# Five late loads of a three-layer macaron kernel move from SP's queue to ACT's, with a new order of steps

## The chip, the cores and the metric

The kernel runs on all 8 cores of one Trainium2 chip, two cores for each of the four batches, with no exchange between them. The metric is the device time of the slowest core in microseconds (us), median over runs. Engines: PE (TensorE), DVE (VectorE), ACT (ScalarE), POOL (GpSimd), SP (SyncE). "PEld" is PE's weight load; SPq and ACTq are the sequencers that issue DMAs and waits.

## The reference, cut to what matters

`x` is 4 x 1024 x 128 in float32. Three layers follow each other:

```
x = x + 0.5 * ffn(layernorm(x))     # layer 0
x = x + attn(layernorm(x))          # layer 1, 16 heads of 8, 4 key/value heads, ALiBi, no mask
x = x + 0.5 * ffn(layernorm(x))     # layer 2, same weights as layer 0

ffn(x): h = rms(x); q, k = rms per head of h@wq, h@wk; v = h@wv
        x = x + causal attention(q, k, v) @ wo      (16 heads of 8)
        xf = rms(x); wts = top 2 of 4 of softmax(xf @ gate)
        x + sum over e of wts[e] * expert_e(xf)     (gelu, silu-gated, three gelus, two gelus)
```

## The kernel before, in words

Each core computes half of one batch's query tiles in the last layer and all of its batch's 8 tiles of 128 tokens before that. A layer is cut into *prep* chunks of two tiles (`PREP`), attention *units* (`UNITS`: query tiles against key tiles, for each of 4 head groups), and *done* chunks (`DONE`: output projection and, in layers 0 and 2, the experts).

**A prep chunk** (steps `p_...`): `p_stats` (DVE, POOL) and `p_norm` (DVE) normalise, `p_turn` transposes on PE and copies on ACT to `hT`, `p_qk` and `p_v` project on PE and are evacuated by ACT. `p_square` (POOL, L1459), `p_sum` (PE L942, DVE L1237 and L1238), `p_root` (ACT, a square root, L1067) and `p_spread` (PE L835, DVE L1244) make the per-head norm. `p_split` cuts each number into three bf16 parts in `PARTS` (ACT L1083, POOL L1467). `p_store` (SP, L1511) is six DMAs per chunk, from `PARTS` in SBUF to `scratch_parts` in HBM, 768 KB together, and `stack` (SP, L1529) is four DMAs that read them back, heads side by side, into the stacks `KS` and `QS`. The stacks hold 48 rows made from data and 16 further rows (`EXTRA`) per half, which carry the mask, the ALiBi terms and the row maxima. Those further rows are loaded once for each of the two stacks in turn: `keys00, rows00, keys01, rows01` for stack 0 (layers 0 and 2), `keys10, rows10, keys11, rows11` for stack 1 (layer 1), each 256 KB onto 16 partitions.

**A unit and head group**: `max` (PE L855 and, on the diagonal, L858; DVE reduces, L1146), `split` (POOL L1429 to L1432), `turn` (PE L868, DVE L1173, SP writes the maxima into the stack, L1542), `score` (PE L878, ACT takes the exponential, L1029), `values` (PE L899), `evac` (ACT L1037), `out` (PE L835, DVE).

**A done chunk** (steps `m_...`): output projection, norm, routing (`m_rexp`, ACT L1100), the experts' matmuls (PE L1000) with Gelu or tanh on ACT (L1114, L1112), `m_down` (PE L1010, DVE L1356 to L1361).

**The loads.** SP issues them all at the start (L1501), in the order of `LOADS`: the first tiles of x, `w_early` (wq, wk, wv; 192 KB), the small ones, the other x, the four for stack 0, then `w_late` (all other weights; 2050 KB) and the four for stack 1 (1024 KB together). `w_late` has one DVE step behind it (L1252), which scales part of it; output projections, experts and layer 1 wait for that. Nothing before layer 1 reads stack 1. All DMAs of the kernel go through SP's one queue, so also the first `p_store`.

**The order of the steps** on every engine is made before the launch, by `plan()`. It runs through time with one cost for each part of a step; whenever an engine is free it takes, of the steps whose needs are met, the one with the highest value: the longest path from it to the end, plus `URGENCY` of its kind, `PREP_URGENCY` or `DONE_URGENCY` of its layer, less `RELUCTANCE` if ACT would have to load another table (`TABLE`: exp, gelu, sqrt) and less `SWITCH_RELUCTANCE` if PE would go to or from `values`. A DMA counts as landed after `LANDING`, whatever else is in the queues; for a `p_store` that is 2.4 us after the 0.65 us of its issue. The engines then run these fixed orders, each step behind semaphore waits. ACT's table loads are put in automatically, ahead of the instruction that needs the table.

Of the kernel before, what the change touches and what calls it, by code (L numbers as in the profile page):

```python
# [57 lines left out]
HROWS = 64  # L58
# [225 lines left out]
def gelus(l, c):  # L284
# [4 lines left out]
    "keys00", "rows00", "keys01", "rows01", "w_late", "keys10", "rows10", "keys11", "rows11"]  # L289

URGENCY = {'diag': -203.4,
           'draw': -165.6,
           'evac': -107.4,
           'load': 41.4,
           'm_ao': 49.8,
           'm_aturn': 125.9,
           'm_down': 21.6,
           'm_gate': 10.4,
           'm_gelu': -1.3,
           'm_logits': -38.5,  # L300
           'm_norm': 68.2,
           'm_out': 62.9,
           'm_rexp': 95.8,
           'm_rms': 30.3,
           'm_route': -97.8,
           'm_silu': 4.8,
           'm_square': 182.9,
           'm_u': 33.1,
           'm_x': 77.0,
           'm_yturn': 53.2,  # L310
           'max': -1.2,
           'ones': -104.6,
           'out': 23.5,
           'p_norm': 137.3,
           'p_qk': 10.0,
           'p_root': -171.5,
           'p_split': -212.8,
           'p_spread': 65.3,
           'p_square': -130.0,
           'p_stats': 64.4,  # L320
           'p_store': 114.8,
           'p_sum': 38.7,
           'p_turn': 39.9,
           'p_v': 14.5,
           'rescale': -149.5,
           'score': 33.4,
           'split': 71.7,
           'stack': -152.8,
           'turn': -1.6,
           'values': -10.7,  # L330
           'w_early': 36.8,
           'w_late': -91.7}
# [4 lines left out]
RELUCTANCE = 36.0  # L337
PREP_URGENCY = [130.6, 95.8, 9.0]
DONE_URGENCY = [48.1, -51.3, -2.4]
SWITCH_RELUCTANCE = 8.3  # L340
# [3 lines left out]
           ("load", "keys01"): 7.0, ("load", "rows01"): 8.0, ("load", "w_late"): 18.0, ("load", "keys10"): 20.0,  # L344
           ("load", "rows10"): 21.0, ("load", "keys11"): 22.0, ("load", "rows11"): 23.0, ("p_store",): 2.4, ("stack",): 2.5}
# [15 lines left out]
def all_steps():  # L361
# [7 lines left out]
    for i, name in enumerate(LOADS):  # L369
        step(("load", name), ("d", 0.5, []))  # L370
    step(("draw",), ("g", 4.5, []))
    step(("ones",), ("v", 0.8, []))
    step(("w_early",), ("v", 0.4, [("d", ("load", n)) for n in ("vectors", "w_early")]))
    step(("w_late",), ("v", 0.97, [("d", ("load", n)) for n in ("vectors", "w_late")]))
# [4 lines left out]
    for i, (l, u, g) in enumerate(SEQ):  # L379
# [4 lines left out]
        for s in maxes:  # L384
# [3 lines left out]
            ps = sorted(ps) + [("d", ("load", f"{k}{l % 2}{e}")) for e in range(2) for k in ("keys", "rows")]  # L388
# [133 lines left out]
def plan():  # L522
# [154 lines left out]
def macaron_kernel(nc, x, weights, vectors, head_of, key_rows, query_rows, out):  # L677
    ctx = ExitStack()
    with ctx:
# [83 lines left out]
        for name in LOADS:  # L763
            sm["d_" + name] = sem("d_" + name)
# [54 lines left out]
        with nc.Block() as block:  # L819
# [195 lines left out]
            def _(act):  # L1015
# [5 lines left out]
                for s in order["s"]:  # L1021
                    if s[0] == "score":
# [464 lines left out]
            def _(sp):  # L1487
                for s in order["d"]:
                    if s[0] == "load":
                        extra = [slice(HROWS * e + EXTRA, HROWS * (e + 1)) for e in range(2)]  # L1490
                        halves = {f"x{c}": slice(lo, lo + n) for c, (lo, n) in enumerate(PREP[0])}
                        to, source = {
                            "vectors": lambda n: (VEC[:, :], vectors), "heads": lambda n: (headsum[:, :], head_of),
# [111 lines left out]
```

## Time and profile before

| | |
|---|---|
| median of 3 runs | 616.17 us (614.53 to 618.31) |
| the profiled execution, its own time | 618.75 us |
| its span on the slowest core (core 4) | 617.0 us |
| spans of the 8 cores | 607.4 to 617.0 us |
| data moved by DMA | 23.99 MB |

The profiled execution lies 2.6 us above the median. All times of rows are microseconds from the start of the span of core 4 unless a row says ns. A row of the timeline is start, duration, engine, line, operation, tiles, count and, in brackets, the idle time before it with what ended it. A row of the chain of waits is start, duration, what. "To landing" is from a DMA's issue to the arrival of its last data.

### The profile page before, as it was taken

What the parts mean: (1) busy time and instruction counts of PE and PEld (TensorE: products, weight loads), DVE (VectorE), ACT (ScalarE), POOL (GpSimd) and SP (SyncE); (2) the same over time, 40 slices, a digit from 0 to 9 for tenths busy, and PEclk for the clock granted to TensorE, in tenths of its full rate; (3) what the DMA queues carried; (4) which work ended last, traced back from release to release, by engine and by line L of the source; (5) the groups of instructions that cost most, each with busy time, mean ns of one, the idle gap of its engine ahead of it and who ended that gap; (6) DMA issues with size and microseconds to landing.
All of it is one profiled execution on the core that took longest, in us unless ns stands there. A gap on an engine that the chain in (4) does not pass through costs nothing.

```text
span 617.0 us, 12718 instructions; the slowest of 8 cores (607.4 to 617.0 us)
## 1 busy us (share of the span) xinstructions
PE 562.1 (91%) x4854; PEld 282.9 (46%) x4854; DVE 433.0 (70%) x1080; ACT 410.1 (66%) x766; POOL 146.9 (24%) x407
## 2 busy tenths in 40 slices
PE   3629999999999999999978999999999999999976
PEld 2417445657544544354312232244334545656755
DVE  4317697685999486886569899987796657296433
ACT  2213657857675877688864677679878978838633
POOL 7223342141413022110301011032203224411110
PEclk9555599989999997999988899999999999999998
DMA  8953220012120002100210000001220110300000
GB/s 128 215 131 105 77 78 2 1 36 70 38 71 3 1 2 57 49 2 1 67 38 2 2 2 2 2 3 33 81 62 4 41 40 3 80 2 2 12 5 5
DMA packets 26077, 23.99 MB, mean 39 GB/s; under 512 B 5728, under 2 KB 23424, under 8 KB 25728
## 3 DMA queue, kind: packets, MB, share of 16 engines
q1 hardware_dynamic: 26016, 23.18, 14.9%
q8 instruction: 38, 0.62, 0.4%
q14 instruction: 23, 0.19, 0.1%
HBM read 13.84 MB, written 8.91 MB: 37 GB/s over the span
## 4 chain that ended last, share of the span: by engine, by line
PE 66%; DVE 18%; DMA 6%; ACT 4%; POOL 2%; issue 2%; SPq 2%; POOLq 0%; DVEq 0%; ACTq 0%
PE PS L878 16%; PE PS L899 16%; DVE NM L1146 13%; PE PS L855 9%; PE PS L1000 9%; PE PS L835 4%; PE PS L858 3%; PE PS L1010 3%; DMA QS<-scratch_parts 3%; DMA scratch_parts<-PARTS 2%; ACT EXPS L1029 2%; PE PS L922 2%; PE PS L868 1%; PE PS L942 1%; DVE WS L1360 1%
## 5 line engine op out<-in xcount | busy, mean ns | idle before, releaser
L1146 DVE TENSOR_REDUCE NM<-PS 128x1 f32<-128x512 f32 (+1 forms) x544 | 314.3, 632 | 78.5 <-PE PS L855 42.8
L1029 ACT ACTIVATE EXPS<-PS 128x512 f32<-128x512 f32 x496 | 279.2, 599 | 95.9 <-PE PS L878 91.7
L878 PE MATMUL PS<-QS,KS 64*128 64x256 bf16 (+2 forms) x992 | 193.1, 280 | 7.7 <-DVE NM L1146 3.7
L855 PE MATMUL PS<-KS,QS 64*128 64x512 bf16 (+1 forms) x544 | 160.6, 382 | 18.4 <-DMA QS<-scratch_parts 15.6
L899 PE MATMUL PS<-EXPS,V 128*32 128x256 f32 (+2 forms) x1984 | 159.5, 398 | 1.8 <-ACT EXPS L1029 1.7
L878 PEld LDWEIGHTS PS<-QS,KS 64*128 64x128 bf16 x992 | 62.5, 94 | 147.8 <-issue 56.1
L855 PEld LDWEIGHTS PS<-KS,QS 64*128 64x128 bf16 x544 | 44.1, 97 | 45.2 <-issue 20.7
L899 PEld LDWEIGHTS PS<-EXPS,V 128*32 128x32 f32 x1984 | 40.9, 109 | 48.9 <-issue 35.4
L1000 PE MATMUL PS<-HID,W 128*128 128x256 f32 (+1 forms) x266 | 61.5, 374 | 0.8 <-ACT HID L1114 0.8
L1429 POOL CAST CT<-NM 128x8 bf16<-128x8 f32 (+2 forms) x44 | 8.5, 192 | 198.5 <-DVE NM L1157 98.9
L1415 POOL TENSOR_SCALAR_AFFINE_SELECT EXPS<-EXPS 128x512 f32<-128x512 f32 x48 | 30.7, 641 | 102.9 <-ACT EXPS L1029 96.5
L858 PE MATMUL PS<-negrows,rowsel 64*128 64x128 bf16 x384 | 50.3, 237 | 0.0
L1000 PEld LDWEIGHTS PS<-HID,W 128*128 128x128 f32 x266 | 44.8, 199 | 11.2 <-issue 4.7
L858 PEld LDWEIGHTS PS<-negrows,rowsel 64*128 64x128 bf16 x384 | 36.5, 105 | 12.1 <-issue 1.7
L1037 ACT ACTIVATE OT<-PS 128x256 f32<-128x256 f32 (+2 forms) x44 | 17.8, 407 | 27.3 <-PE PS L899 27.1
L1467 POOL TENSOR_TENSOR SQ<-QK,PARTS 128x256 f32<-128x256 f32 (+1 forms) x24 | 15.0, 630 | 52.3 <-ACT PARTS L1083 52.2
L1114 ACT ACTIVATE HID<-PS 128x512 f32<-128x512 f32 (+2 forms) x42 | 19.3, 505 | 11.8 <-PE PS L1000 11.5
L1029 ACT ACT_TABLE_LOAD x19 | 24.4, 1283 | 0.3
L1010 PE MATMUL PS<-W,HID 128*128 128x96 f32 x192 | 23.3, 278 | 0.5 <-ACT HID L1114 0.5
L1010 PEld LDWEIGHTS PS<-W,HID 128*128 128x128 f32 x192 | 22.0, 192 | 2.2 <-issue 1.3
L1173 DVE COPY CTS<-PS 24x256 bf16<-24x256 bf16 (+3 forms) x44 | 12.6, 286 | 14.2 <-PE PS L868 13.5
L835 PE MATMUL PS<-ident,OT 128*128 128x128 f32 x96 | 19.8, 299 | 1.2 <-ACT OT L1037 0.7
(116 smaller groups left out, 456.0 us busy)
## 6 DMA issues: line engine op xcount, KB each, us to landing
KS<-scratch_parts SPq DMA_DIRECT2D x24, 192.0 KB
scratch_parts<-PARTS SPq DMA_DIRECT2D x20, 192.0 KB, 2.1
QS<-scratch_parts SPq DMA_DIRECT2D x16, 192.0 KB
scratch_parts<-PARTS SPq DMA_DIRECT2D x20, 128.0 KB, 2.0
W<-weights SPq DMA_DIRECT2D x1, 2050.0 KB, 17.4
scratch_parts<-PARTS SPq DMA_DIRECT2D x24, 64.0 KB, 1.7
KS<-key_rows SPq DMA_DIRECT2D x4, 256.0 KB, 14.9
QS<-query_rows SPq DMA_DIRECT2D x4, 256.0 KB, 16.1
```

The lines of the kernel that those rows point to most:

```text
L835: last = pe.transpose(to[:, t * P:(t + 1) * P], source(t), ident[:, :])
L855: last = pe.matmul(to[:, 0:hi - lo], head_of_stack(QS, g, l, j, a, 1), head_of_stack(KS, g, l, j, lo // P, (hi - lo) // P), start=True, st ...
L858: last = pe.matmul(to[:, at - lo:at - lo + P], rowsel[rows_of(g), k, :], negrows[rows_of(g), k, :], start=False, stop=(k == 1))
L878: last = pe.matmul(to[:, k * n * P:(k + 1) * n * P], head_of_stack(KS, g, l, j + k, kt, 1), head_of_stack(QS, g, l, j + k, lo, n), start=T ...
L899: last = pe.matmul(to[32 * j:32 * j + 32, (lo - a0) * P:na * P], V[:, l % 2, kt, VW * h:VW * h + 32], exps(l, u, g, kt)[:, j, :], start=(k ...
L1000: last = pe.matmul(to[:, k * n:(k + 1) * n], wcol(name, at, at + P), rows, start=(i == 0), stop=(i == len(src) - 1))
L1010: last = pe.matmul(to[:, e * OUTW:(e + 1) * OUTW], hidden[:, k, t * P:(t + 1) * P], wcol(f"d{e}", k * D + KEEP0, (k + 1) * D), start=(k == ...
L1029: act.activation(exps(l, u, g, kt)[:, j:j + many, :], ring_bank(s, many * n).rearrange("p (j n) -> p j n", j=many), ACT.Exp).then_inc(sm[" ...
L1037: act.activation(OT[:, i % 2, 0:UNITS[l][u][1] * P], sums_bank(l, u, g), ACT.Copy).then_inc(sm["s_evac"], 1)
L1114: act.activation(m.RAW[name][:, :, 0:n], raw, ACT.Gelu).then_inc(sm["s_gelu"], 1)
L1146: dve.tensor_reduce(NM[:, i % 2, (lo - k0 * P) // BANK, a - a0, j:j + 1], ring_bank(s, hi - lo), AXX, ALU.max, negate=True).then_inc(sm["v ...
L1415: pool.affine_select(out=square, in_=square, compare_op=ALU.is_ge, fill=0.0, base=0, pattern=[[0, 4], [1, P]], channel_multiplier=-1).then ...
```

## The change

The five late loads leave `LOADS` and become steps of ACT, each with the need that `rows01`, the last of the first loads, has landed. ACT's program waits for that on the semaphore, once, and then issues the DMAs on its own queue, wherever the planner puts them between its other steps. In the planner such a step costs ACT 0.1 us and lands 16 or 20 us later. All urgencies, both reluctances and the layers' urgencies have other values, so the order of all steps is another one. No computing instruction is added or taken away, apart from the table loads, whose number follows from the order. The diff, cut (all 41 urgencies differ; five of them are shown):

```diff
--- before.py
+++ after.py
@@ -286,63 +286,64 @@
 
 
 LOADS = ["x0", "w_early", "vectors", "heads"] + [f"x{c}" for c in range(1, len(PREP[0]))] + [
-    "keys00", "rows00", "keys01", "rows01", "w_late", "keys10", "rows10", "keys11", "rows11"]
+LATE_LOADS = ["w_late", "keys10", "rows10", "keys11", "rows11"]
...
-           'load': 41.4,
...
-           'm_rexp': 95.8,
...
-           'p_qk': 10.0,
...
-           'p_root': -171.5,
...
-           'w_late': -91.7}
...
+           'load': -175.4,
...
+           'm_rexp': 356.5,
...
+           'p_qk': 424.1,
...
+           'p_root': -320.5,
...
+           'w_late': 27.7}
...
-RELUCTANCE = 36.0
-PREP_URGENCY = [130.6, 95.8, 9.0]
-DONE_URGENCY = [48.1, -51.3, -2.4]
-SWITCH_RELUCTANCE = 8.3
+RELUCTANCE = 71.6
+PREP_URGENCY = [144.1, 102.8, 27.2]
+DONE_URGENCY = [76.6, 45.8, 71.9]
+SWITCH_RELUCTANCE = 22.1
...
-           ("load", "keys01"): 7.0, ("load", "rows01"): 8.0, ("load", "w_late"): 18.0, ("load", "keys10"): 20.0,
-           ("load", "rows10"): 21.0, ("load", "keys11"): 22.0, ("load", "rows11"): 23.0, ("p_store",): 2.4, ("stack",): 2.5}
+           ("load", "keys01"): 7.0, ("load", "rows01"): 8.0, ("load", "w_late"): 16.0, ("load", "keys10"): 20.0,
+           ("load", "rows10"): 20.0, ("load", "keys11"): 20.0, ("load", "rows11"): 20.0, ("p_store",): 2.4, ("stack",): 2.5}
@@ -368,10 +369,12 @@
 
     for i, name in enumerate(LOADS):
         step(("load", name), ("d", 0.5, []))
+    for name in LATE_LOADS:
+        step(("load", name), ("s", 0.1, [("d", ("load", LOADS[-1]))]))
     step(("draw",), ("g", 4.5, []))
     step(("ones",), ("v", 0.8, []))
     step(("w_early",), ("v", 0.4, [("d", ("load", n)) for n in ("vectors", "w_early")]))
-    step(("w_late",), ("v", 0.97, [("d", ("load", n)) for n in ("vectors", "w_late")]))
+    step(("w_late",), ("v", 0.97, [("s" if n in LATE_LOADS else "d", ("load", n)) for n in ("vectors", "w_late")]))
     late = ("v", ("w_late",))
...
-            ps = sorted(ps) + [("d", ("load", f"{k}{l % 2}{e}")) for e in range(2) for k in ("keys", "rows")]
+            ps = sorted(ps) + [("s" if l % 2 else "d", ("load", f"{k}{l % 2}{e}")) for e in range(2) for k in ("keys", "rows")]
@@ -541,7 +544,7 @@
             users[d].append(op)
 
     def length(op):
-        if op[0] == "d":
+        if op[0] == "d" or op[1][0] == "load":
             return ops[op][0] + LANDING.get(op[1][:2], LANDING.get(op[1][:1], DMA_US))
...
@@ -754,13 +757,15 @@
         nth, counted = {}, {}
         for e in "tsvg":
             for s in order[e]:
+                if s[0] == "load":
+                    continue
                 name = SIGNALS.get((e, s[0]), OTHERS.get(e))
                 counted[name] = counted.get(name, 0) + 1
                 nth[e, s] = counted[name]
...
-        for name in LOADS:
+        for name in LOADS + LATE_LOADS:
...
+        def load_of(name):
+
+            extra = [slice(HROWS * e + EXTRA, HROWS * (e + 1)) for e in range(2)]
+            halves = {f"x{c}": slice(lo, lo + n) for c, (lo, n) in enumerate(PREP[0])}
+            to, source = {
+                "vectors": lambda n: (VEC[:, :], vectors), "heads": lambda n: (headsum[:, :], head_of),
+                "w_early": lambda n: (W[:, 0:WAT["gate"]], weights[:, 0:WAT["gate"]]),
+                "w_late": lambda n: (W[:, WAT["gate"]:], weights[:, WAT["gate"]:]),
+                **{f"keys{b}{e}": lambda n: (KS[extra[int(n[-1])], int(n[-2]), :], key_rows)
+                   for b in range(2) for e in range(2)},
+                **{f"rows{b}{e}": lambda n: (QS[extra[int(n[-1])], int(n[-2]), :], query_rows[int(n[-2]), int(n[-1])])
+                   for b in range(2) for e in range(2)},
+                **{k: lambda n: (x_tiles[:, halves[n]], x_source[:, halves[n]]) for k in halves}}[name](name)
+            return to, source
 
@@ -1019,7 +1039,11 @@
                     act.activation(to, src, ACT.Copy, scale=scale).then_inc(sm["s_work"], 1)
 
                 for s in order["s"]:
-                    if s[0] == "score":
+                    if s[0] == "load":
+                        act_waits.wait_ge("d_rows01", sm, 16)
+                        to, source = load_of(s[1])
+                        act.dma_start(to, source).then_inc(sm["d_" + s[1]], 16)
+                    elif s[0] == "score":
@@ -1487,17 +1511,7 @@
             def _(sp):
                 for s in order["d"]:
                     if s[0] == "load":
-                        extra = [slice(HROWS * e + EXTRA, HROWS * (e + 1)) for e in range(2)]
...
+                        to, source = load_of(s[1])
                         sp.dma_start(to, source).then_inc(sm["d_" + s[1]], 16)
```

## Rows read from the trace of the kernel before

**Rows 1.** The page: busy time, then the span in 40 slices of 15.4 us

```profile
PE 562.1 (91%) x4854; PEld 282.9 (46%) x4854; DVE 433.0 (70%) x1080; ACT 410.1 (66%) x766; POOL 146.9 (24%) x407
...
PE   3629999999999999999978999999999999999976
...
PEclk9555599989999997999988899999999999999998
DMA  8953220012120002100210000001220110300000
```

**Rows 2.** Windows: length, busy PE, PEld, DVE, ACT, POOL, clock, DMA share, GB/s

```profile
0.00:43.14 43.14, 15.20 (x56) 11.89 (x57) 11.65 (x41) 11.36 (x25) 19.51 (x49) 0.73 0.83 167
43.14:617.00 573.86, 546.92 (x4798) 271.02 (x4798) 421.35 (x1039) 398.77 (x741) 127.36 (x358) 0.95 0.10 29
300.00:350.00 50.00, 43.42 (x230) 10.64 (x233) 34.97 (x63) 29.51 (x56) 4.45 (x15) 0.86 0.10 29
600.00:617.00 17.00, 9.87 (x57) 8.76 (x57) 5.68 (x28) 5.41 (x11) 1.10 (x3) 0.80 0.02 4
```

**Rows 3.** The chain of waits, 0 to 70 us

```profile
16.62 0.64 ACT SQ L1067
...
21.69 0.91 SPq L1511
22.60 0.04 issue
22.64 11.82 DMA scratch_parts<-PARTS
34.48 0.83 SPq L1529
...
36.76 6.14 DMA QS<-scratch_parts
42.90 0.24 issue
43.14 0.40 PE PS L855 x2
```

**Rows 4.** The timeline of SP, 0 to 80 us: the DMA issues

```profile
6.14 0.42 SPq L1501 DMA_DIRECT2D W<-weights  x1
...
8.36 0.43 SPq L1501 DMA_DIRECT2D QS<-query_rows  x1
19.07 4.08 SPq L1511 DMA_DIRECT2D scratch_parts<-PARTS  x6
```

**Rows 5.** Landing of the issue at 5.7 us, rows01 (tile QS)

```profile
L1501 SPq DMA_DIRECT2D QS<-query_rows x1: 420/420/420, 5.7 to 5.7; - x1
...
DMA to landing us min/median/max: 11.6/11.6/11.6
```

**Rows 6.** Landing of the issue at 8.4 us, rows11 (tile QS)

```profile
L1501 SPq DMA_DIRECT2D QS<-query_rows x1: 430/430/430, 8.4 to 8.4; - x1
...
DMA to landing us min/median/max: 23.3/23.3/23.3
```

**Rows 7.** The page's DMA issues: count, size, median us to landing

```profile
scratch_parts<-PARTS SPq DMA_DIRECT2D x20, 192.0 KB, 2.1
```

**Rows 8.** The timeline of ACT, 12 to 22 us

```profile
14.25 0.39 ACT L1019 ACTIVATE V<-PS 128x256 f32<-128x256 f32 x1 [0.80 <-PE PS L930]
14.65 1.28 ACT L1067 ACT_TABLE_LOAD   x1
16.62 0.63 ACT L1067 ACTIVATE SQ<-ROOT 128x512 f32<-128x512 f32 x1 [0.68 <-DVE ROOT L1238]
```

**Rows 9.** The chain of waits over the whole span, its longest pieces

```profile
307.58 5.74 DMA QS<-scratch_parts
...
436.77 1.28 ACT L1067
```

**Rows 10.** The chain of waits, 596 to 617 us

```profile
605.76 1.28 ACT L1114
```

**Rows 11.** Landing of the issue at 0.8 us, x0, alone in the queue (tile X)

```profile
L1501 SPq DMA_DIRECT2D X<-x x1: 442/442/442, 0.8 to 0.8; - x1
...
DMA to landing us min/median/max: 2.5/2.5/2.5
```

More of the change, by code:

```diff
@@ L288 @@
 LOADS = ["x0", "w_early", "vectors", "heads"] + [f"x{c}" for c in range(1, len(PREP[0]))] + [
-    "keys00", "rows00", "keys01", "rows01", "w_late", "keys10", "rows10", "keys11", "rows11"]
-URGENCY = {'diag': -203.4,
-           'draw': -165.6,
-           'evac': -107.4,
-           'load': 41.4,
[L295 to L302, printed above, removed]
-           'm_rexp': 95.8,
[L304 to L314, printed above, removed]
-           'p_qk': 10.0,
-           'p_root': -171.5,
[L317 to L331, printed above, removed]
-           'w_late': -91.7}
@@ new lines @@
+    "keys00", "rows00", "keys01", "rows01"]
+LATE_LOADS = ["w_late", "keys10", "rows10", "keys11", "rows11"]
+URGENCY = {'diag': -269.1,
+           'draw': -36.7,
+           'evac': -288.6,
+           'load': -175.4,
+           'm_ao': 101.3,
+           'm_aturn': 178.1,
+           'm_down': 38.7,
+           'm_gate': -0.9,
+           'm_gelu': 22.5,
+           'm_logits': 59.1,
+           'm_norm': 120.6,
+           'm_out': -11.4,
+           'm_rexp': 356.5,
+           'm_rms': 151.6,
+           'm_route': -188.8,
+           'm_silu': 2.5,
+           'm_square': -80.5,
+           'm_u': 59.3,
+           'm_x': 47.9,
+           'm_yturn': 194.3,
+           'max': -8.3,
+           'ones': 175.3,
+           'out': 28.8,
+           'p_norm': 119.9,
+           'p_qk': 424.1,
+           'p_root': -320.5,
+           'p_split': -225.3,
+           'p_spread': 5.8,
+           'p_square': -41.1,
+           'p_stats': 36.7,
+           'p_store': 201.5,
+           'p_sum': -24.1,
+           'p_turn': -9.8,
+           'p_v': -3.3,
+           'rescale': -198.6,
+           'score': 24.0,
+           'split': 54.0,
+           'stack': -244.6,
+           'turn': 8.8,
+           'values': 6.1,
+           'w_early': -160.3,
+           'w_late': 27.7}
@@ L1489, in _ @@
                     if s[0] == "load":
-                        extra = [slice(HROWS * e + EXTRA, HROWS * (e + 1)) for e in range(2)]
-                        halves = {f"x{c}": slice(lo, lo + n) for c, (lo, n) in enumerate(PREP[0])}
-                        to, source = {
-                            "vectors": lambda n: (VEC[:, :], vectors), "heads": lambda n: (headsum[:, :], head_of),
-                            "w_early": lambda n: (W[:, 0:WAT["gate"]], weights[:, 0:WAT["gate"]]),
-                            "w_late": lambda n: (W[:, WAT["gate"]:], weights[:, WAT["gate"]:]),
-                            **{f"keys{b}{e}": lambda n: (KS[extra[int(n[-1])], int(n[-2]), :], key_rows)
-                               for b in range(2) for e in range(2)},
-                            **{f"rows{b}{e}": lambda n: (QS[extra[int(n[-1])], int(n[-2]), :], query_rows[int(n[-2]), int(n[-1])])
-                               for b in range(2) for e in range(2)},
-                            **{k: lambda n: (x_tiles[:, halves[n]], x_source[:, halves[n]]) for k in halves}}[s[1]](s[1])
+                        to, source = load_of(s[1])
                         sp.dma_start(to, source).then_inc(sm["d_" + s[1]], 16)
```

## The prediction

> **What bounds the kernel now.** I read the page's slices first. They show three regimes: PE is idle for most of the first 45 us while the DMA digit is 9, then PE is at 9 in all but a few slices to the end, with DVE 70% and ACT 66% busy over the span [rows 1]. The windows give the sizes: before 43.14 us PE is busy 15.2 us of 43.1 while the DMA engines are 83% busy; in the 573.9 us after it PE is busy 546.9 us, so idle for only 27.0 us, of which 6.6 us lie in 300 to 350 and 7.1 us behind 600 [rows 2]. So what the start loses reaches the end nearly one for one, and what a new order can win in the rest must come from those 27 us, or from PE time that is itself stretched by other engines.
>
> Then the chain of waits for the start. The square root of chunk 0 runs at 16.62 us. SP issues the six stores of its parts, the last at 22.64, and that one lands 11.82 us later. Only at 34.48 can the four reads into the stacks go out, the last at 36.76, and it lands after 6.14 us. The first `max` is at 43.14 [rows 3]. A store of 192 KB takes 2.1 us in the median of the kernel [rows 7]. So some 9.7 us of the 11.8 are a queue. The landings say whose: rows01, issued at 5.67, lands at 17.3 [rows 5], and rows11, the last late load, issued at 8.36, lands at 31.7 [rows 6]; the stores, issued from 19.07 to 23.15 [rows 4], stand behind it and are done 2.8 us later, at 34.46 [rows 3]. The late loads thus hold the queue for 31.7 - 17.3 = 14.4 us.
>
> **The five loads leave SP's queue.** SP's issues from 6.14 to 8.79 go away [rows 4]. SP is idle until 19.07, so this wins nothing by itself. x, the early weights and rows01 stood ahead of them, and their landing I leave as it is.
>
> **The five loads on ACT.** Where do they stand in ACT's order? In the planner rows01 is the eleventh load of 0.5 us with a landing of 8.0, so the late loads are ready at 13.5 us, and a step costs ACT 0.1. ACT's idle time is large there: the evacuation of V ends at 14.64, the square root starts at 16.62, released by DVE [rows 8]. A step that is ready beats one that isn't, whatever the urgencies, so I put all five ahead of `p_root` of chunk 0. On the chip ACT then stands at the wait until rows01 has landed, 17.3 us [rows 5], not 13.5. Behind it in line are the five issues, then the sqrt table, then the square root. The trace has no DMA issued by ACT. From below it is nothing. The nearest row is SP's same five issues, 8.79 - 6.14 = 2.65 us [rows 4], and I take it; twice that is the upper bound. The table load, 1.28 us, ran in idle time ahead of the root [rows 8]; now it follows the issues. The root starts at 17.3 + 2.65 + 1.28 = 21.2 instead of 16.62, 4.6 us late, and so does everything up to the stores: issued from 23.7 to 27.8 instead of 19.07 to 23.15. If the cover of the queue were gone, this would cost the full 4.6 us; today it is covered, since the stores only wait in the queue.
>
> **When do the stores land?** Lower bound: nothing of the late loads is in their way, and the last lands 2.1 us after its issue at 27.2, at 29.4 [rows 7]. Upper bound: the DMA engines have the same work in all, and the stores get their turn last. The late loads start later: ACT's issue at 17.3, and the first data of a DMA alone in the queue is there about 2.5 us after the issue [rows 11], of which I count 1.7 as idle engines; so 17.3 + 1.7 + 14.4 = 33.4, and the stores' 2.8 us make 36.2. The trace shows no two queues side by side. The two ends, 29.4 and 36.2, are equally near, since the stores have a queue of their own but the same engines; I take the middle, 32.6. The row in between is 34.46 today. From there to the first `max` is 43.14 - 34.46 = 8.7 us [rows 3], unchanged: first `max` at 41.3, with bounds 38.1 and 44.9. **That is -1.9 us, from -5.0 to +1.8.** What is late next is the stack read of 6.14 us, which nothing here shortens.
>
> **The late weights and stack 1.** The weights' DVE step stands some 16 us behind the issue in the planner, 29.6 us, and even the upper bound has the weights landed before 33.4. Their readers start near 99 us in layer 0; stack 1 is read by layer 1. Both are free; if DVE did come to L1252 before the landing, `max` reductions would wait behind it, up to 3.8 us, at a time when there is nothing to reduce yet. I count nothing.
>
> **The new order.** It is another list on all five engines, and the trace can only bound it. The one change that can be priced is the doubled reluctance against table loads: five of the 44 loads stand on the chain, 1.28 us each, the first at 436.77 and the last at 605.76 [rows 9, 10], 6.4 us together. I take half of that, -3.2. Upper end of the gain: all 6.4 and half of the idle 5.74 us at 307.58, where the stack of layer 1's last chunk lands late (its `p_qk` is now far more urgent) [rows 9]: -9.3. On the other side, one more stall of that size: +5.7. The choice is nearer to the gain because the stalls that are there have rows, and a new one has none.
>
> **The sum.** -1.9 - 3.2 = -5.1 on the profiled execution's 618.75, so 613.65. Against the median of the runs, 2.6 us lower, 616.17 - 5.1 = **611.1 us**. Ends: -5.0 - 9.3 = -14.3 gives 601.9, and +1.8 + 5.7 = +7.5 gives 623.7.
>
> **The rivals.**
> *The queues are as good as separate.* The stores land by 29.4, the first `max` is at 38.1: -5.0, with -3.2 from the order 608.0, and with the whole -9.3 it is 601.9. For it: only the queue explains 9.7 of the 11.8 us [rows 3, 7]. Against it: from 0 to 43 us the DMA engines are 83% busy and the bytes are the same [rows 2].
> *The stores come last.* ACT stands at its wait until 17.3, the root comes 4.6 us late, and the stores, on the same busy engines, land only when the late loads have: first `max` at 44.9, +1.8; without a gain of the order 616.17 + 1.8 = 618.0. It decides from the point where the late loads still run when the last store is issued (27.2), and they do (33.4). The Trainium skill bears on this, "DMA: Bandwidth & Descriptors". Its section "Issuing engines are not separate DMA queues" says that DMAs of several engines end up on the same 16 DMA engines and that issuing from more of them saves only the issue; "Queues, rings and completion order" has each engine take turns between its queues and adds that a completion increment lands only after all earlier writes of that engine, from other queues too. By the first the queue wins nothing and the price is that of this rival; turns between the queues alone would give the middle that I took. The trace has one queue, so it decides neither.
> *The order loses.* A stall like the one at 307.58 appears elsewhere, +5.7, and the start gives nothing or loses 1.8: 621.9 to 623.7.
> *It doesn't do what it says.* The loads land behind the square root in ACT's order; then it isn't late, the stores go out from 19.07 with the late loads just begun, and land in the same bounds less the 4.6 us below: -1.9 to -6: it ends as the first or second.
>
> **How the numbers follow.** My forecast, part of the gain at the start and part from the order: 0.45. Separate queues, with or without much from the order: 0.22. Stores last: 0.18. The order loses: 0.15. About 1% (6.2 us) is what a measurement of this kernel can tell from no change. Faster by over 1% is below 610.0: some two fifths of the forecast's share, four fifths of the second's and little of the third's, 0.38. Slower by over 1% is above 622.3: half of the last and a tenth of the third's, with what I can't name, 0.14. The rest, 0.48, is within 1%. The range 601 to 622 leaves out the last few us of both ends, about 2 in 10.
>
> **What would show it.** In the changed kernel's profile: five DMA issues on ACT's sequencer between 17 and 20 us; the sqrt table and L1067 right behind them, near 21 us; the stores issued from about 23.7, and the last one's landing between 29.4 and 36.2; the first L855 near 41; fewer table loads than 44, and fewer than five on the chain. I am wrong if the root isn't late, if the first `max` moves by more than 5 us either way, or if the time moves by more than 5 us while the first `max` stands still: then the order did it.

## The result, and the profile after

The changed kernel takes 624.68 us in the median of 4 runs (621.81 to 624.87), the kernel before 616.39 us beside it. The ratio on record is 1.0099, with a 95% interval from 1.0067 to 1.0131: slower by about 1%, some 6 us (the two medians stand 8.3 us apart), where I had forecast 611.1 and a range from 601 to 622. All ratios leave out slow executions (one die over 1% longer than the other at a lower clock, or the time over 1.5% above the fastest of the kernel), and since the new order itself spreads the cores by their clock, they rest on 6 of 12 executions in e8_order_only_again, 4 of 10 in e7_changed_filled_wait and 2 of 6 in e10_clean_new_filled, where the medians of all executions are 1.005, 1.001 and 0.997 of the kernel before. The profiled execution took 624.87 us; its slowest core is core 0.

I read the cores first. The view lists span and mean granted clock of each:

```profile
core 0: 623.0 us, clock 0.912
core 1: 604.7 us, clock 0.990
core 2: 617.4 us, clock 0.920
core 3: 613.3 us, clock 0.977
core 4: 602.6 us, clock 0.948
...
die 0 (median of its cores): 615.3 us, clock 0.949
die 1 (median of its cores): 610.1 us, clock 0.939
```

Before, the eight spans lay between 607.4 and 617.0. Now they lie between 602.6 and 623.0, and the long ones have the low clock. The mean of the eight is 612.3 us, against 613.0 before. So in this execution an average core lost nothing; the slowest did, and the metric is the slowest. (Over its four executions the changed kernel has a mean core of 614.2 us and a longest of 621.8; the executions of the kernel before beside the experiments, where the cores were listed too, have 612 to 613 and 617 to 619.)

Then the start, as in [rows 8]. The timeline of ACT, 14 to 24 us:

```profile
14.16 0.38 ACT L1039 ACTIVATE V<-PS 128x256 f32<-128x256 f32 x1 [0.80 <-PE PS L950]
17.23 0.39 ACTq L1045 DMA_DIRECT2D W<-weights  x1
...
18.59 1.70 ACTq L1045 DMA_DIRECT2D KS<-key_rows  x1
20.32 0.57 ACTq L1045 DMA_DIRECT2D QS<-query_rows  x1
20.92 1.28 ACT L1091 ACT_TABLE_LOAD   x1 [6.37 <-issue]
22.21 0.63 ACT L1091 ACTIVATE SQ<-ROOT 128x512 f32<-128x512 f32 x1
```

The five issues stand ahead of the root, from 17.23 to 20.89, and the table load behind them. The chain of waits, 20 to 50 us, answers to [rows 3]:

```profile
22.21 0.64 ACT SQ L1091
...
29.01 10.59 DMA scratch_parts<-PARTS
39.62 0.83 SPq L1543
...
41.90 6.54 DMA QS<-scratch_parts
48.44 0.24 issue
48.68 0.40 PE PS L875 x2
```

The stores went out 5.6 to 6.4 us later and took nearly as long as before, 10.59 us where 11.82 us stood. The first `max` starts at 48.68, not at 43.14. Two landings say why, that of W (issued at 17.2) and of the last late load (issued at 20.3), which answer to [rows 6]:

```profile
L1045 ACTq DMA_DIRECT2D W<-weights x1: 385/385/385, 17.2 to 17.2; - x1
...
DMA to landing us min/median/max: 13.2/13.2/13.2
...
L1045 ACTq DMA_DIRECT2D QS<-query_rows x1: 570/570/570, 20.3 to 20.3; - x1
...
DMA to landing us min/median/max: 17.3/17.3/17.3
```

The last late load lands at 20.3 + 17.3 = 37.6 instead of 31.7, and the stores still land behind it, at 39.6. The windows of the changed kernel say where the time went that the DMA engines had (length, busy PE, PEld, DVE, ACT, POOL, clock, DMA share, GB/s; the share can pass 1 where packets overlap):

```profile
15.00:20.00 5.00, 0.38 (x4) 0.28 (x3) 0.78 (x2) 0.00 (x0) 0.00 (x0) 0.61 0.17 52
20.00:25.00 5.00, 2.10 (x7) 1.93 (x8) 0.87 (x2) 2.69 (x4) 0.28 (x1) 0.50 1.00 282
...
48.68:623.00 574.32, 552.70 (x4798) 275.99 (x4798) 422.76 (x1039) 407.40 (x747) 126.12 (x358) 0.93 0.11 29
```

And the same stretch of the kernel before, core 4:

```profile
15.00:20.00 5.00, 3.43 (x16) 2.87 (x16) 1.65 (x4) 2.55 (x5) 0.88 (x2) 0.64 0.94 338
```

From 15 to 20 us the DMA engines were busy for 0.94 of the time before and are busy for 0.17 now. The gap is longer than the time between `rows01`'s landing (17.2) and the first data behind ACT's issue:

```profile
15.00:16.00 1.00, 0.38 (x4) 0.28 (x3) 0.55 (x2) 0.00 (x0) 0.00 (x0) 1.00 0.01 0
18.00:19.00 1.00, 0.00 (x0) 0.00 (x0) 0.00 (x0) 0.00 (x0) 0.00 (x0) 0.50 0.00 0
19.00:20.00 1.00, 0.00 (x0) 0.00 (x0) 0.00 (x0) 0.00 (x0) 0.00 (x0) 0.50 0.86 262
```

And what the two queues moved from 25 to 34 us, while the stores were already issued (packets, MB, share of 16 engines; q10 carries 3.15 MB in all, the five late loads; q1 is SP's):

```profile
q10 hardware_dynamic: 150, 1.44, 108.6%
q1 hardware_dynamic: 11, 0.01, 0.6%
```

So it is the data of the stores that waited, not only the news of their landing.

The window from 48.68 on closes the ledger. In the 574.32 us behind the first `max` PE is busy 552.70, so idle 21.62. Against [rows 2] that is 5.3 us less idle time and 5.8 us more busy time for the same 4,798 matmuls. With the 5.5 us of the start this is the whole difference of the spans: 5.5 - 5.3 + 5.8 = 6.0. More time for the same matmuls points to the clock. The windows from 75 to 100 us, of the changed kernel's core 0 and then its core 1:

```profile
75.00:100.00 25.00, 25.00 (x157) 9.89 (x159) 14.93 (x31) 9.81 (x22) 7.32 (x20) 0.50 0.23 64
...
75.00:100.00 25.00, 25.00 (x263) 11.72 (x261) 23.36 (x50) 16.59 (x36) 11.84 (x28) 1.00 0.22 66
```

Both have PE busy all the time. Core 0 gets 157 matmuls done at clock 0.50 (1.2 GHz), core 1 gets 263 done at 1.00 (2.4 GHz). In the kernel before, all eight cores stood at 1.00 here. Records of the clock are missing on some cores, but the durations of one matmul tell it as well. L878 on core 0 and on core 1, 75 to 100 us:

```profile
L878 PE MATMUL PS<-negrows,rowsel x40: 311/311/311, 74.7 to 99.3; 64*128 64x128 bf16 x40
...
L878 PE MATMUL PS<-negrows,rowsel x54: 216/216/216, 74.9 to 99.4; 64*128 64x128 bf16 x54
```

### The profile page after: what moved, and what is told of

The parts are those of the page before. It is cut to its first block, busy times and chain, and to the rows that moved or that the text cites. A ratio compares the mean times of both kernels' runs of the same rounds, so it can differ in the third digit from the quotient of the medians.

```text
span 623.0 us, 12758 instructions; the slowest of 8 cores (602.6 to 623.0 us)
## 1 busy us (share of the span) xinstructions
PE 566.5 (91%) x4854; PEld 286.6 (46%) x4854; DVE 434.7 (70%) x1080; ACT 418.7 (67%) x772; POOL 145.5 (23%) x407
## 3 DMA queue, kind: packets, MB, share of 16 engines
q10 hardware_dynamic: 272, 3.15, 2.5%
## 4 chain that ended last, share of the span: by engine, by line
PE 72%; DVE 13%; DMA 6%; ACT 3%; SPq 2%; issue 2%; ACTq 1%; POOL 1%; POOLq 0%; DVEq 0%
PE PS L919 19%; PE PS L898 18%; PE PS L875 11%; DVE NM L1170 9%; PE PS L1020 8%; PE PS L855 5%; PE PS L878 3%; PE PS L1030 3%; DMA QS<-scratch_parts 3%; DMA QS<-query_rows 2%; DMA scratch_parts<-PARTS 2%; PE PS L942 2%; PE PS L888 1%; ACT EXPS L1053 1%; PE PS L989 1%
## 5 line engine op out<-in xcount | busy, mean ns | idle before, releaser
L1053 ACT ACTIVATE EXPS<-PS 128x512 f32<-128x512 f32 x496 | 278.0, 601 | 101.7 <-PE PS L898 96.4
L898 PE MATMUL PS<-QS,KS 64*128 64x256 bf16 (+2 forms) x992 | 195.2, 283 | 5.6 <-DVE NM L1170 2.9
L875 PE MATMUL PS<-KS,QS 64*128 64x512 bf16 (+1 forms) x544 | 165.8, 386 | 17.1 <-DMA QS<-scratch_parts 15.3
L919 PE MATMUL PS<-EXPS,V 128*32 128x256 f32 (+2 forms) x1984 | 163.2, 407 | 1.3 <-ACT EXPS L1053 1.3
L898 PEld LDWEIGHTS PS<-QS,KS 64*128 64x128 bf16 x992 | 64.2, 95 | 142.7 <-issue 49.9
L875 PEld LDWEIGHTS PS<-KS,QS 64*128 64x128 bf16 x544 | 45.6, 97 | 41.3 <-issue 19.8
L1020 PE MATMUL PS<-HID,W 128*128 128x256 f32 (+1 forms) x266 | 60.0, 374 | 1.7 <-ACT HID L1138 1.3
L878 PE MATMUL PS<-negrows,rowsel 64*128 64x128 bf16 x384 | 53.0, 239 | 0.0
L878 PEld LDWEIGHTS PS<-negrows,rowsel 64*128 64x128 bf16 x384 | 38.3, 105 | 15.2 <-issue 6.7
L855 PE MATMUL PS<-ident,OT 128*128 128x128 f32 x96 | 21.5, 316 | 1.3 <-ACT OT L1061 0.7
L1138 ACT ACTIVATE HID<-PS 128x512 f32<-128x512 f32 (+2 forms) x42 | 19.6, 505 | 4.5 <-PE PS L1020 4.1
```

What stands on the lines that cost most here:

```text
L855: last = pe.transpose(to[:, t * P:(t + 1) * P], source(t), ident[:, :])
L875: last = pe.matmul(to[:, 0:hi - lo], head_of_stack(QS, g, l, j, a, 1), head_of_stack(KS, g, l, j, lo // P, (hi - lo) // P), start=True, st ...
L878: last = pe.matmul(to[:, at - lo:at - lo + P], rowsel[rows_of(g), k, :], negrows[rows_of(g), k, :], start=False, stop=(k == 1))
L898: last = pe.matmul(to[:, k * n * P:(k + 1) * n * P], head_of_stack(KS, g, l, j + k, kt, 1), head_of_stack(QS, g, l, j + k, lo, n), start=T ...
L919: last = pe.matmul(to[32 * j:32 * j + 32, (lo - a0) * P:na * P], V[:, l % 2, kt, VW * h:VW * h + 32], exps(l, u, g, kt)[:, j, :], start=(k ...
L1020: last = pe.matmul(to[:, k * n:(k + 1) * n], wcol(name, at, at + P), rows, start=(i == 0), stop=(i == len(src) - 1))
```

## The experiments

I began with three theories. A: the late start costs the time (A1 by ACT's stand in front of the root, A2 by the two queues on the same engines). B: the new order does. C: what hurts is the clock of PE, which comes back late in the first 110 us. D came later: the loss at the start is the time in which the DMA engines have nothing to do. This table is worked out from the eight cores of each profile: the first `max`; when the matmuls' durations are back at those of 2.4 GHz after the long slow stretch of the first 115 us, on the first and the last core; the end of the first third of attention (the eighth evacuation of a unit, mean); the mean and the longest span. The clock falls again later in every kernel, for 3 to 17 us at a time (most often near 230 to 350 us and behind 580 us, on many cores also near 120 to 140 us); that is part of PE's busy time, but not of this column.

```
                        first max     clock back    1st third   mean    longest
before                  41.7-43.7      51- 75         124      613.0    617.0
changed                 45.8-49.6      73-108         137      612.3    623.0
e1_queue_only           45.2-49.0      54- 78         126      613.8    620.1
e2_order_only           42.0-43.6      70- 86         129      603.8    608.6
e8_order_only_again     41.4-45.1      71-107         134      612.2    622.7
e3_root_first           49.4-52.2      79- 95         138      615.6    621.6
e11_changed_no_wait     42.2-46.1      72-103         134      612.1    622.5
e7_changed_filled_wait  47.6-49.5      48- 82         127      606.3    614.5
e4_sp_after_stack2      32.1-34.3      82-114         143      620.2    628.7
e5_clean_old_order      32.4-39.0      40- 66         113      601.2    605.9
e6_clean_new_order      33.3-35.2      63- 94         125      601.7    608.6
e9_clean_old_filled     32.9-35.8      34- 63         112      602.0    605.4
e10_clean_new_filled    33.4-37.1      60- 92         122      602.9    620.7
```

**The queue without the order.** The order of before; only the five loads move, to ACT ahead of the root.

```diff
+            order[e] = [s for s in order[e] if s not in late]
+        at = order["s"].index(("p_root", 0, 0))
+        order["s"][at:at] = late
```

> The order of all steps is that of the kernel before; only the five late loads are moved, to ACT's queue ahead of the square root of chunk 0. Theory A (the start): ACT stands at its wait and issues until 20.9 us, the root is at about 22, the stores land near 39.6 and the first max is near 48 us, 5 us late, and the time is about 616.4 + 5 = 621 to 622 us. Theory B (the new order is what costs): the time stays within 2 us of the kernel before, below 618.5 us, although the first max is late.

Measured: ratio 1.0071 (1.0045 to 1.0098). The first `max` is as late as in the changed kernel. So the start alone costs some 4 us of the changed kernel's 6, and it is theory A that accounts for it.

**The order without the queue.** The order of the changed kernel, with the loads on SP right behind `rows01`, where they were.

```diff
+        at = order["d"].index(("load", LOADS[-1])) + 1
+        order["d"][at:at] = late
```

> The order of all steps is that of the changed kernel; only the five late loads are back on SP's queue, right behind rows01. Theory A: the root is at about 16.6, the first max near 43 us, and the time is 5 us or more below the changed kernel, 608 to 619 us. Theory B: the time stays at 622 us or above, though the first max is at 43.

> The order-only kernel once more, on this chip and in five rounds, since its executions lay far apart. If the new order is sensitive to when PE's clock comes back, the cores of one execution lie 10 to 25 us apart (those of the kernel before 10 to 13), the median core is 5 us or more below the kernel before, and the slowest core is within 1% of it.

e2_order_only ran four times, at 611.2, 624.3, 625.0 and 648.7 us, too far apart for a ratio; its profile is of the fastest, with a longest span of 608.6. e8_order_only_again is the same kernel in twelve executions from 613.3 to 626.0: ratio 1.0013 (0.9976 to 1.0049). Its profile is of one at 624.7, with spans from 599.2 to 622.7. Both profiles have the same first `max` as before. The order alone changes nothing that the ratio can tell, and it spreads the cores: in the six executions behind the ratio the longest and the shortest lie 14 to 22 us apart, in those of the kernel before beside them 3 to 18. The expected median core, 5 us or more below the kernel before, is nearly there in those six (608.2 against 612.4, so 4 us), and not in the profile (612.6). In the profile, core 0 and core 3 behind their first `max`:

```profile
42.50:604.00 561.50, 538.16 (x4798) 272.04 (x4798) 422.33 (x1039) 406.17 (x747) 126.65 (x358) 0.96 0.11 30
...
43.10:622.70 579.60, 557.24 (x4798) 278.90 (x4798) 423.91 (x1039) 407.40 (x747) 126.24 (x358) 0.98 0.10 29
```

The idle time is 23.3 and 22.4 us, some 4 less than before, on both. PE's busy time differs by 19 us: core 0 is back at 2.4 GHz at 71 us, core 3 at 107 us. (The clock column of core 3 says 0.98; here it was the durations of the matmuls that told.)

**Which part of the start?** If ACT's stand in front of the root is the cost, the root must go first. The changed kernel with the loads behind `p_split(0, 0, 1, 2)` on ACT:

```diff
+        at = order["s"].index(("p_split", 0, 0, 1, 2)) + 1
+        order["s"][at:at] = late
```

> As the changed kernel, but in ACT's order the five late loads stand behind the last of ACT's splits of chunk 0, so that neither the root nor the stores wait for them. Theory A1 (ACT held up): the stores are issued from 19 us, before the late loads, have the DMA engines nearly alone, land by 26, and the first max is near 35 us. Theory A2 (the engines share, whatever the order of issue): the stores land near 30 to 34 and the first max is at 39 to 43. In both the time is below the changed kernel's, by 6 to 13 us: 611 to 619 us.

Measured: ratio 1.0102 (1.0062 to 1.0142). The root is back at 17.12 us and the stores go out by 22.3, and the first `max` is later still. The chain of waits of this kernel:

```profile
22.34 19.06 DMA scratch_parts<-PARTS
...
41.42 0.83 SPq L1548
```

The last store waits for 19.06 us. Neither A1 nor A2 had that: it isn't ACT that delays the stores. The late loads are issued from 20.97 us, 3.7 later than in the changed kernel, and the stores land behind them, 1.8 later. The six stores themselves tell more than their last one. To landing, of the one issued at 20.8 and of the next, issued at 21.4, with ACT's first issue between them:

```profile
DMA to landing us min/median/max: 3.7/3.7/3.7
...
DMA to landing us min/median/max: 18.4/18.4/18.4
```

What was issued ahead of the large loads was through at once, what was issued 0.4 us behind the first of them, on the other queue, came behind three of the five, and the last store behind all. And in the wait between the first loads and the late ones the DMA engines stood idle. This gave theory D.

The changed kernel without ACT's wait for `rows01` tests it from the other side:

```diff
-                        act_waits.wait_ge("d_rows01", sm, 16)
```

> The changed kernel without ACT's wait for rows01: the five late loads are issued by ACT in the same place of its order, from about 14.6 instead of 17.2 us, while the last of the first loads are still under way. Theory D (what is late is the late loads themselves, because the DMA engines stand idle between rows01's landing and the first data of the new queue): the DMA engines stay busy from 15 to 20 us, the root is 2.6 us earlier, near 19.6, the stores' last landing comes 4 to 5 us earlier, near 35, and the first max is near 43 to 44 us, as in the kernel before. Theory E (two queues on the same engines are slower than one): the stores' last landing stays above 37.5 and the first max above 46 us.

The issues start at 14.62; the DMA share from 15 to 20 us is 0.70, and the first `max` comes 3.3 us earlier in the mean. The windows from 14 to 19 us of the kernel before, of this one and of the changed one, each on its slowest core:

```profile
14.00:19.00 5.00, 2.95 (x16) 2.58 (x16) 1.72 (x5) 2.67 (x4) 0.55 (x1) 0.74 0.84 266
...
14.00:19.00 5.00, 2.41 (x11) 2.06 (x10) 0.78 (x2) 0.38 (x1) 0.40 (x1) 1.00 0.50 157
...
14.00:19.00 5.00, 1.16 (x10) 0.97 (x8) 1.05 (x3) 0.38 (x1) 0.19 (x1) 0.71 0.00 0
```

The engines were busy for 4.2, 2.5 and 0.0 us of these five, and the last store lands at 34.5, 36.6 and 39.6. So 1.7 us of lost engine time go with a landing 2.1 us later, and 4.2 with 5.1. The landing lies between what D (near 35) and E (above 37.5) expected, and the lost time accounts for nearly all of it: for the landing D holds. The time doesn't follow: ratio 1.0123 (1.0084 to 1.0162), with PE's clock back between 72 and 103 us, although the first `max` is only 1.4 us later in the mean than in e8_order_only_again. The last store, from the chain of waits, and an issue on ACT that took 2.45 us:

```profile
26.46 10.14 DMA scratch_parts<-PARTS
...
15.03 2.45 ACTq L1044 DMA_DIRECT2D KS<-key_rows  x1
```

**The loads out of the way.** The order of the changed kernel, all five loads on SP behind the third stack of chunk reads, `stack(0, 2)`, and DVE's step of the late weights further back:

```diff
+        at = order["d"].index(("stack", 0, 2)) + 1
+        order["d"][at:at] = late
+        order["v"].remove(("w_late",))
+        order["v"].insert(order["v"].index(("p_spread", 0, 3, 1)) + 1, ("w_late",))
```

> As the changed kernel, but the late loads are issued by SP behind the stack reads of chunk 2, and DVE's scaling of the late weights stands behind the last spread of chunk 3. The queue is free for the first stores: they land 2 to 3 us after the last issue, near 25.5, the stack is read by 34, and the first max is near 34 us, 14 us before the changed kernel's. Theory A: the time falls as far, to 609 to 612 us. Rival C (the clock): PE comes to work earlier but at half clock until 75 us or later, and less than half of the 14 us arrives at the end: 618 us or more.

The start does what was expected: the last store lands 3.41 us after its issue, and the first `max` is at 33, 9.6 us ahead of before in the mean. Yet the ratio is 1.016 (1.0083 to 1.0238). The chain of waits, and the windows behind it:

```profile
21.41 3.41 DMA scratch_parts<-PARTS
...
56.39 22.67 DMA QS<-CTS
```

```profile
56.40:79.10 22.70, 7.44 (x45) 2.75 (x42) 5.70 (x11) 4.65 (x7) 2.06 (x4) 0.50 0.83 144
79.10:100.00 20.90, 20.90 (x126) 8.21 (x127) 12.04 (x24) 8.20 (x18) 6.54 (x16) 0.50 0.26 77
```

A `turn` writes its maxima into the stack (QS<-CTS) through the same queue. It now stands behind 3 MB of loads for 22.67 us, PE is busy 7.44 of 22.70 us, and stays at half the clock until 82 to 114 us. The start won 9.6 us, this one stall left PE idle for 15.3. So this run can't say what the clock alone costs (rival C).

So the loads were spread: the weights right behind `rows01`, and the other four one behind each of the four turns after `stack(0, 3)`. Once with the order of before, once with the new one.

```diff
+        d.insert(d.index(("load", LOADS[-1])) + 1, late[0])
+        at = d.index(("stack", 0, 3))
+        turns = [s for s in d[at:] if s[0] == "turn"][:4]
+        for s, load in zip(turns, late[1:]):
+            d.insert(d.index(s) + 1, load)
```

> The order of all steps is that of the kernel before, all loads are on SP's queue: the late weights right behind rows01 as before, the four loads of stack 1 each behind one of the four turns after the stack reads of chunk 3, where a following DMA is 5 us or more away. Only 6.3 us of the weights' transfer are then ahead of the first stores. The stores land near 26, the first max is near 35 us, 8 us before the kernel before. Theory A (the start carries over): the slowest core falls by 5 to 8 us, to a ratio of 0.987 to 0.992. Theory C (half clock and the work itself eat it): less than 3 us arrive, ratio above 0.995.

> The same clean start with the changed kernel's order of steps. First max near 35 us, 13 us before the changed kernel's. Theory A: the exponentials of the first group and the eighth evacuation come 8 to 13 us earlier than in the changed kernel (near 124 to 129 instead of 137), the last third keeps its 158 us, and the slowest core ends at 605 to 612 us. Theory C (the new order leaves PE at half clock until 90 to 110 us on some cores, whenever it starts): some core still ends above 617 us.

With the order of before: 607.7 us, ratio 0.984 (0.9804 to 0.9875), 1.6% faster than the kernel before. With the new order: 611.13 us, ratio 0.9885 (0.9851 to 0.9919). The chain of the first:

```profile
22.57 2.85 DMA scratch_parts<-PARTS
...
25.43 0.83 SPq L1552
...
27.71 6.23 DMA QS<-scratch_parts
```

The last store lands 2.85 us after its issue, not 11.82. The first `max` comes 8.1 us earlier in the mean of the cores, and 1.6% of 618.18 us is 9.9 us at the end. In the profiles the mean span falls by 11.8 us: the 8.1 of the start and 3.8 less busy time of PE, whose clock is back at 40 to 66 us instead of 51 to 75. So the start carries in full, and the rest goes with the clock. The new order says the same: against the changed kernel its first `max` comes 13.8 us earlier, and the ratio falls from 1.0099 to 0.9885, some 13 us. It has the same mean core as the old one (601.7 against 601.2), but one core is without the clock until 94 us, and that is the longest (608.6, inside what theory A expected).

**Is the clock a cause or only a companion?** The changed kernel with 80 matmuls whose results are not read: 20 ahead of the first `p_spread`, 60 ahead of the first `max`, where PE stands idle.

```diff
+                    for _ in range({("p_spread", 0, 0, 0): 20, first: 60}.get(s, 0)):
+                        pe.matmul(spare, ident[:, :], ident[:, :], start=True, stop=True)
```

> The changed kernel with 80 further matmuls of 128 columns in float32 on PE, whose results nobody reads: 20 ahead of the first spread of chunk 0 and 60 ahead of the first max, in a bank that the first values step overwrites. PE is kept at work while it waits for ACT and for the stack. Theory C: PE comes to the first max at the full clock or gets it back soon after (before 60 us), the eighth evacuation is near 131 us on all cores instead of 131 to 144, and the slowest core ends below 618 us. Theory A: the clock's return has no part in it; the cores keep their spread of 131 to 144 us at the eighth evacuation.

The first `max` is 1 us later than in the changed kernel. Everything else is the same program, and the ratio to before is 0.9909 (0.9862 to 0.9957), where the changed kernel has 1.0099. PE enters the first `max` at 2.4 GHz, and the last core is back at 82 us instead of 108. So some 12 us of the slowest core (1.9% of 616) hang on the clock. That is by the four executions behind the ratio; the median of all ten, 1.001, would make it half of that. Nor did all cores do what was expected: four kept the clock from the first `max` on, one lost it for 4 us and three for 17 to 27 us, and five fell to half of it near 250 us for 10 to 14 us. The timeline of PE shows the fill (each float32 matmul leaves two records) and the first `max` at a short duration:

```profile
34.12 14.93 PE L862 MATMUL PS<-ident 128*128 128x128 f32 x120
48.98 0.29 PE L879 MATMUL PS<-KS,QS 64*128 64x256 bf16 x2
```

I tried the same with the two kernels whose loads are spread, with 40 such matmuls in smaller gaps.

```diff
+                fills = {("p_spread", 0, 0, 0): 7, ("p_v", 0, 2): 5, ("p_sum", 0, 1): 3, ("p_spread", 0, 1, 0): 7, first: 18}
```

> The kernel e5 (clean start, order of before) with 40 matmuls of 128 columns whose results nobody reads, in PE's waits between 16 and 34 us: 7 ahead of the first spread, 5, 3 and 7 in the waits of chunk 1, 18 ahead of the first max. Theory C: cores at which e5 had the full clock back by 42 to 48 us had their eighth evacuation at 106 to 114 us, those at 59 to 66 us at 115 to 117; if the fills hold the clock, all cores come to 106 to 112, and the slowest core ends 4 to 8 us below e5, at a ratio to the kernel before of 0.972 to 0.979. Rival: the fills run at half clock and delay the first max by up to 4 us, and the ratio stays at 0.984 or above.

> The same fills with the changed kernel's order (the kernel e6). The cores lose their spread in the first third: eighth evacuation at 112 to 120 us on all instead of 119 to 129, the last third keeps its 158 us. Theory C: the new order then beats the old one, since its last third is 12 us shorter and its first third no longer waits for the clock: ratio 0.965 to 0.975, below e9. Rival: the new order's middle, 311 to 323 us, keeps it level with e9 or above.

Ratios 0.9848 (0.98 to 0.9897) and 0.9894 (0.9812 to 0.9977), as without the fill; both intervals leave out what theory C expected (0.972 to 0.979 and 0.965 to 0.975), so both forecasts missed. The old order had the clock at its first `max` on all cores, and seven of the eight lost it again until 56 to 63 us; why is open. The fill wins nothing where the clock comes back by 66 us anyway. In the new order all cores were at half the clock from 37 us on at the latest, seven until 60 to 70 us and one until 92 (its span is 620.7), so this fill did not hold the clock, and the cores kept their spread.

## Why the prediction was wrong, point by point

The ledger of the profiles, each core behind its first `max`, in us:

| kernel, core | first `max` | PE busy | PE idle | span |
|---|---|---|---|---|
| before, 4 | 43.1 | 546.9 | 26.9 | 617.0 |
| before, 3 (clock back at 51) | 43.1 | 536.5 | 27.8 | 607.4 |
| changed, 0 (108) | 48.7 | 552.7 | 21.6 | 623.0 |
| changed, 1 (73) | 46.8 | 534.4 | 23.5 | 604.7 |
| e1_queue_only, 4 | 48.5 | 544.8 | 26.8 | 620.1 |
| e8_order_only_again, 3 (107) | 43.1 | 557.2 | 22.4 | 622.7 |
| e7_changed_filled_wait, 4 (82) | 49.0 | 541.9 | 23.6 | 614.5 |
| e5_clean_old_order, 7 (59) | 34.2 | 544.5 | 27.2 | 605.9 |

- *The loads stand ahead of the root on ACT, which waits until `rows01` has landed.* Right: 17.23 against 17.3. The issues took 3.66 us, not 2.65, since one took 1.70; the root was at 22.21, not 21.2, the last store's issue at 29.0, not 27.2.
- *The stores land at 32.6.* This is the step that failed. They landed at 39.6, outside even the upper bound of 36.2. I took the middle between a queue of their own and their turn last. They came last, and the rival that says so named the mechanism. But it was mis-sized too: it had the last late load land at 33.4, which is 16.1 us behind ACT's first issue; it landed at 37.6, 20.4 us behind it, and on the slowest cores of e1_queue_only, e3_root_first and e11_changed_no_wait the distance is 20.3, 19.9 and 20.1. I counted the engines as idle for 1.7 us from `rows01`'s landing at 17.3 on. The windows say that hardly any data moved from 14 us to 19, and that the share was 0.86 again from 19 to 20: the 1.8 us from the issue to the data were about right, but the 3 us before the landing were lost too, in which the late loads had kept the engines busy before (0.84 from 14 to 19). That is what a wait for the landing of the load ahead throws away. The term is +5.5 us instead of -1.9.
- The Trainium skill, "DMA: Bandwidth & Descriptors", says in "Issuing engines are not separate DMA queues" that the DMAs of several engines share the same 16 DMA engines and interleave there. The trace agrees that the second queue brought no engines of its own: in e3_root_first the last store, issued on SP at 22.3 among the late loads' issues on ACT (20.97 to 23.70), landed at 41.4. It shows little interleaving, though: from 25 to 34 us of the changed kernel SP's queue moved 0.01 MB beside the 1.44 MB of ACT's. "Queues, rings and completion order" in the same page of the Trainium skill has turns between the queues by packet, and completions that land only after earlier writes. My "middle" came from turns, and the 0.01 MB is far from them. Nor is a late completion what held the stores here, since their data had not moved. What kept SP's queue back isn't shown.
- *From the landing to the first `max`, 8.7 us.* 48.68 - 39.62 = 9.1. Right within 0.4 us.
- *The late weights and stack 1 are free.* Nothing waited for them in the changed kernel. Right.
- *The new order, -3.2 us, by fewer table loads.* The reason failed: ACT has 50 table loads instead of 44, by the page's groups 19 at L1138, 17 at L1053, 7 at L1124, 6 at L1091, 1 at L1039. But only three instead of five stand on core 0's chain, and PE's idle time fell by 5.3 us. The new order gave that gain back as busy time of PE, for which the sum had no term; all in all it is worth 0.1% (e8_order_only_again, -0.2 to +0.5), not -3.2 us. That the idle time alone came out with my sign is luck, since its reason failed.
- *What the sum had no term for.* Against core 4 of before, the same matmuls took 5.8 us longer on core 0 and 12.5 us less on core 1. The prediction doesn't speak of the clock, though the slices behind 43 us of the kernel before show 0.50 [rows 1]; so it left it as it was. It isn't a constant: with the old order it came back at 40 to 78 us in three profiles without a fill, with the new one at 63 to 108 in the six that have neither a fill nor the stall of e4_sp_after_stack2. In the changed kernel core 1 had it at 73 us and ended its first third at 131, core 0 at 108 and ended it at 144: the clock 35 us later, the end of the first third 13. The other 5 us of the 18 between their busy times lie behind it, where the clock falls again. And a program whose time is that of its slowest core pays for the spread.
- *"If the first `max` moves by more than 5 us."* It moved by 5.5, so by my own sign I was wrong. Of the 1.0% the start alone costs 0.7 (e1_queue_only) and the order alone 0.1 (e8_order_only_again); the two together lie within the interval of the whole. The order's 0.1 is a gain and a loss that cancel on the slowest core: less idle time, and a clock that comes back later. With the waits of the start filled the changed kernel is at 0.9909.
- *The fourth rival, the loads behind the square root.* It didn't happen, but its range was wrong too: the lower end of -5.0 less the 4.6 us is -9.6, not -6. e3_root_first is such a kernel, and its first `max` came 7 us late instead of early.

With the measured terms the sum is +5.5 - 5.3 + 5.8 = +6.0, where I had -1.9 - 3.2. These are the terms of two profiled executions, core 4 before and core 0 after.

**Open.** Why the new order gets the clock back later isn't settled. In both orders PE is busy all the time from 50 us on, and the steps from 43 to 110 us are of the same kinds in another sequence. Nor do I know why the eight cores, with one program and like data, differ by 35 us in it. No kernel here keeps the new order and changes only those steps. And e11_changed_no_wait (1.0123) and e8_order_only_again (1.0013) have nearly the same start and the same clock in their profiles; what makes the one slower isn't known.

## What to carry to other kernels

A second engine's queue brings no second set of DMA engines: here stores issued ahead of the large loads landed at once, and those issued behind them, though on another queue, landed with the last of them or later. To get a small urgent transfer ahead of large ones, issue the large ones later or between the small ones, one at a time (here 1.6% faster), and a wait for a landing ahead of the next issue leaves the engines idle (a share of 0.00 from 14 to 19 us here). When a transfer is moved, list all that is issued behind it in the same queue, the small writes of later steps too. On eight cores, split a difference into start, idle time and busy time of PE for each core; if busy time changed for the same matmuls, look at the clock before you look for a stall.

## What the runs showed of the hardware that I had not expected

- Issuing a DMA isn't of one price: five issues in a row took 2.65 us on SP and 3.66 on ACT, where a single one took 1.70 us, or 2.45 in e11_changed_no_wait.
- A store issued on SP's queue 0.4 us behind the first of five large loads on ACT's landed after 18.4 us, the one issued just ahead of it after 3.7 (e3_root_first, core 0).
- PE was busy in every slice from 50 to 100 us on core 0 and had the lower clock for most of it (0.57 in the mean), while core 1 with the same program had the full clock from 73 us on.
- Eighty matmuls without a reader, in PE's waits of the first 49 us, made the changed kernel 1.9% faster by the ratios (0.9909 against 1.0099, each to the kernel before), though they made the first `max` 1 us later.
